# Loops of a fused transformer block written out, with constants for registers

**Profiler page.** The page is one execution under the profiler, slowest core; times in us unless marked ns, Lnnn a source line. Parts: engine busy times, 40 slices in busy tenths (PEclk is TensorE's granted clock), DMA queues, the critical chain, the costliest instruction groups (busy, mean ns, idle before and its releaser), DMA issues. The chain is left out here.

```text
span 2988.9 us, 56615 instructions
## 1 busy us (share of the span) xinstructions
PE 2607.9 (87%) x18392; PEld 1609.4 (54%) x18392; DVE 2186.8 (73%) x3086; ACT 1712.4 (57%) x3167; POOL 583.5 (20%) x1209
## 2 busy tenths in 40 slices
PE   2694799999998998989989999839999969999998
PEld 2583333333333333333333333239999958888887
DVE  5572998888887888888888889036666647777774
ACT  3341277776776777767777777624444425444543
POOL 0111111211121111211111211024434311121111
PEclk7897599999999999998999999869999989999999
DMA  5587313330333033303321330031111000000000
GB/s 99 189 290 167 41 19 55 55 55 18 52 55 55 18 52 56 55 11 59 55 37 29 59 55 13 12 96 60 64 64 57 28 1 15 15 15 21 14 15 22
DMA packets 116442, 160.67 MB, mean 54 GB/s; under 512 B 42123, under 2 KB 75662, under 8 KB 110030
## 3 DMA queue, kind: packets, MB, share of 16 engines
q1 hardware_dynamic: 102206, 152.20, 23.7%
q10 hardware_dynamic: 13968, 5.02, 0.9%
HBM read 94.14 MB, written 61.34 MB: 52 GB/s over the span
## 5 line engine op out<-in xcount | busy, mean ns | idle before, releaser
L998 ACT ACTIVATE prob<-p_score 128x512 f32<-128x512 f32 x2176 | 1141.7, 603 | 516.4 <-PE p_score L1022 513.6
L949 DVE TENSOR_REDUCE part_max<-p_peak 128x2 f32<-128x1024 f32 x896 | 1063.8, 1217 | 214.5 <-PE p_peak L1055 207.2
L1022 PE MATMUL p_score<-q_op,k_op 50*128 50x512 f32 (+3 forms) x2560 | 875.4, 426 | 91.9 <-ACT prob L998 38.4
L1055 PE MATMUL p_peak<-k_op,q_op 48*128 48x512 f32 (+3 forms) x2560 | 885.4, 444 | 13.0 <-DVE part_max L949 11.4
L1022 PEld LDWEIGHTS p_score<-q_op,k_op 50*128 50x128 f32 x2560 | 411.9, 191 | 627.8 <-ACT prob L998 438.0
L1077 PE MATMUL p_out<-prob,v_op 128*32 128x512 f32 (+3 forms) x5120 | 613.5, 562 | 21.8 <-ACT o_t L1004 21.8
L1055 PEld LDWEIGHTS p_peak<-k_op,q_op 48*128 48x128 f32 x2560 | 407.3, 195 | 28.9 <-DVE part_max L949 24.1
L908 POOL TENSOR_SCALAR_AFFINE_SELECT prob<-prob 128x256 f32<-128x256 f32 (+1 forms) x448 | 190.6, 439 | 590.8 <-ACT prob L998 590.7
L1077 PEld LDWEIGHTS p_out<-prob,v_op 128*32 128x32 f32 x5120 | 110.4, 111 | 204.4 <-issue 100.2
L1623 PE MATMUL d_y<-down_half,d_hidden 128*128 128x256 f32 x1536 | 193.2, 286 | 3.5 <-DVE d_hidden L1388 2.6
L1623 PE MATMUL e_y<-down_half,e_hidden 128*128 128x256 f32 x1536 | 192.4, 285 | 2.6 <-DVE e_hidden L1388 2.6
(11 more groups left out here) (142 smaller groups left out, 2699.9 us busy)
## 6 DMA issues: line engine op xcount, KB each, us to landing
q_op<-q_parts SPq DMA_DIRECT2D x96, 256.0 KB, 8.9
k_op<-k_parts SPq DMA_DIRECT2D x96, 256.0 KB, 9.5
q_parts<-a_parts SPq DMA_DIRECT2D x32, 512.0 KB, 3.5
k_parts<-a_parts SPq DMA_DIRECT2D x32, 512.0 KB, 5.2
ctx<-o_t SPq DMA_DIRECT2D x64, 256.0 KB, 3.8
a_x<-in_L_attn_a_x SPq DMA_DIRECT2D x16, 512.0 KB, 5.9
d_x_in<-in_L_attn_a_x SPq DMA_DIRECT2D x16, 512.0 KB, 3.7
d_num<-ctx SPq DMA_DIRECT2D x64, 128.0 KB
```

What stands on the lines that cost most here:

```text
L949: dve.tensor_reduce(part_max[:, g, 2 * p:2 * p + 2, at], tile, AX.X, ALU.max)\
L998: act.activation(prob[:, i % ST.PBUF, par, :], p_s[:, ST.place(z, s, par)], ACT.Exp, scale=SCALE)\
L1022: return pe.matmul(out[:, at:at + n], k_op[z][half(par, ROWS), p, kb * P:(kb + 1) * P], q_op[z][half(par, ROWS), p, q0:q0 + n], start=True ...
L1055: return pe.matmul(bank[:, at:at + n], q_op[y][half(par, PROD), p, q0:q0 + P], k_op[y][half(par, PROD), p, key:key + n], start=start, stop ...
```

**Starting point.**

| what | value |
|---|---|
| time, median of 3 | 2993.25 us (2991.59 to 2994.56) |
| profiled execution, its own time | 2990.36 us |
| profiled execution, span of the profile | 2988.9 us |
| TensorE matmul busy | 2607.9 us, 87% |
| VectorE busy | 2186.8 us, 73% |
| ScalarE busy | 1712.4 us, 57% |
| GpSimd busy | 583.5 us, 20% |
| instructions in the profile | 56,615 |
| mean granted TensorE clock | 0.937 of full speed |

**Task.**

```python
x = x + attention(layernorm(x))      # 4 sequences x 2048 x 256, 16 heads of 16, causal
x = x + ffn(layernorm(x))            # 256 -> 1024 -> 256, butterfly weights, exact GELU
x = x + retention(layernorm(x))      # a decayed running sum along the sequence, three matrices, a gate
x = x + ffn(layernorm(x))            # the same weights again
```

```python
q, k, v = x @ W_q, x @ W_k, x @ W_v               # split in 16 heads of 16
scores = where(causal, -inf, einsum(q, k))
ctx = einsum(softmax(scores / 4), v)
return ctx @ W_o + b_o
```

**Modification.** The loops are replaced by loops of the program that builds the kernel, so every block and every unit has instructions of its own, and its number is a constant. The order of the work, the buffers and the counts waited for are the same.

```diff
@@ project_phase and block_pass: sequences(eng, body)
             for j in range(BPS):
                 body(0, j)
-            with eng.Fori(1, BATCH - 1) as b:
+            for b in range(1, BATCH):
                 for j in range(BPS):
                     body(b, j)
-            for j in range(BPS):
-                body(BATCH - 1, j)
@@ attention_phase: units(eng, step)
             for z in range(2):
                 for s in range(N):
                     step(z, z, s, z > 0, True)
-            with eng.Fori(1, UNITS // 2 - 1) as i:
-                for z in range(2):
-                    for s in range(N):
-                        step(2 * i + z, z, s, True, True)
+            for u in range(2, UNITS - 2):
+                for s in range(N):
+                    step(u, u % 2, s, True, True)
             for z in range(2):
                 for s in range(N):
                     step(UNITS - 2 + z, z, s, True, z == 0)
```

**Estimate beforehand.** Attention was taken as one long chain, a tight ring of TensorE, VectorE and ScalarE where every small delay reaches the end. 2993.25 - 60.7 (twelve units) - 3.5 (projection, second pass) = 2929 us, range 2915 to 2947.

**After the run.** Run time went down by 1.5%.

The changed kernel took 2951.12 us (median of four runs, 2940.1 to 2953.81) beside 2993.9 us for the kernel before (2991.59 to 2996.88). The ratio is 0.985, 95% interval 0.9823 to 0.9876: faster by 43 us, 22 us less than forecast and 4 us outside the range. The profiled execution took 2952.03 us, its span is 2950.3 us, 38.6 us under the span before.

A forecast was written before the change was run, and what follows sets the result against it.

The forecast's parts named there:

- The sum: Whole kernel: 2993.25 us less 60.7 for attention's twelve units and 3.5 for projection and second pass, giving 2929 us.
- Twelve units of 1206.7 us that would take 1146: Attention's twelve looped units, written out at 95.5 us each, would save 60.7 us, all on the path.
- Registers in the waits at about 3.5 us a unit: Attention: registers instead of constants in the waits cost about 3.5 us a unit, 99.0 against 95.4 us.
- A loop turn at 3.5 to 4 us more: Attention: a unit holding a loop turn takes about 3.5 to 4 us more; TensorE's weight loads idle 3.27 us there.
- The first pass, said to gain nothing: First pass: no gain, since looped blocks come every 26.4 us and all sixteen every 26.5 us.
- The 3.5 us for the projection and the second pass: Projection and second pass together: 3.5 us saved, allowing each of their 16 looped blocks a sixteenth of a unit's 3.5 us.
- The strongest way to the other side: Attention: run-once code stalls at all fourteen later units instead of five turns, about 3029 us; slower by over 0.2% given 0.04.

**Why the prediction was wrong.**

The main cause of the measured outcome is a gain of 58.7 us in the twelve middle units of attention (1206.7 to 1148.0 us), of which the last unit gave 26.6 us back because TensorE's clock there fell to half. The prediction had the first part, not the second; without the second the kernel would have come to about 2925 us, inside the range (an estimate, 2951 less 26.6).

- The sum, 2993.25 less 60.7 for the twelve units and 3.5 for the rest: the step that failed is what it left out. It carried the end of attention over unchanged, and that stretch went from 186.4 to 213.0 us, with TensorE at half clock for its last 84.8 us. With 46 more matmuls in the last unit, which nobody reads, the stretch took 185.5 us at clock 0.99, and the kernel 2943.4 us. It is not payment for denser units: more work lifted the clock instead of lowering it. The kernel before had this risk too. Its clock fell in the same unit and came back after 13.7 us (1892.6 to 1906.3), so 186.4 us was the time of one outcome of two; the times and clocks of its other executions suggest that it, too, sometimes gets the worse one.
- Twelve units of 1206.7 us that would take 1146: right in size for the first profile of the change, 1148.0 us, and partly luck. Other executions of the same written-out units took 1164.6 and 1168.6 us, a gain of 38 to 42 us instead of 60.7. The units are on the path, as the prediction said: their 58.7 us, less the 26.6, and 6.5 us elsewhere add up to the 38.6 us by which the span is shorter.
- Registers in the waits at about 3.5 us a unit: too much. The prediction compared a written-out unit of 95.4 us with a looped unit of 99.0 us and put the difference down to registers. The changed kernel's first middle unit, with constants, took 98.6 us as well. Both slow units ran at 0.97 of the full clock. Units without any half clock take 93.6 to 95.1 us written out and 95.4 to 96.1 us looped, so registers cost some 1.3 us a unit, about 16 us in all by this estimate. The rest of the difference went with half clock: in the looped unit 3.4 us of it behind a wait of 1.51 us for the next unit's keys, and 3.4 us near its end.
- A loop turn at 3.5 to 4 us more: too little. Units with a turn took 6.4 us more than other looped units, and four turns fewer, with the registers kept, took 28.9 us off, 7.2 us each. TensorE's branch alone takes 3.4 us (45 ns on ScalarE and GpSimd), and half clock stood behind each of the five turns. A stall of TensorE alone, put five times into the written-out kernel without any loop, cost 3.8 us a unit and had half clock behind it each time; behind the second of them a matmul took 0.76 us instead of 0.48. The two errors of size made up for each other, since the sum went by the whole stretch.
- The first pass, said to gain nothing: right, 398.9 and 398.8 us; TensorE's branch in the passes takes 76 to 238 ns.
- The 3.5 us for the projection and the second pass: measured were 0.9 us ahead of the twelve units and 5.6 us behind attention. In other profiles the written-out remainder behind attention took 1044.4 to 1050.1 us and the looped one 1050.7 and 1051.1, so 5.6 us is the size of its scatter.
- The strongest way to the other side, a stall at every written-out unit because its code runs only once: none is there; three written-out units in a row took 94.1 to 94.6 us.

Turns and registers at these prices make 48 us of the 58.7 (five times 6.4 and twelve times 1.3). The other 11 us were not told apart; the first profile of the change had less half clock in its units than any other here.

Open remains why the clock, once down in the last unit, came back within 13.7 us in one kernel and stayed down to the end of attention in the other, for 84.8 us in one profile and 61 us in a second. TensorE was busy for 80.1 of those 84.8 us. The clock also stayed down for 51.2 us, with TensorE busy throughout, in one profile that had the added matmuls, where only TensorE was written out and the other engines kept their loop.

**What to carry to other kernels.**

Writing a loop out pays where TensorE turns in a dense stream: a turn cost 6 to 7 us here, and a stall of TensorE alone, with the slow clock behind it, 3.8 us. Registers in the waits cost about 1.3 us in a unit of 95 us, and loops whose branch took 0.2 us gave next to nothing. Before a quick written-out stretch is compared with a slow looped one, the half clock in both has to be looked at, or the clock is mistaken for the loop. And a stage in which TensorE runs thin beside another engine can lose its clock whatever was done ahead of it, so a forecast should hold both times of that stage, here 186 and 213 us.

**What the runs showed of the hardware.**

- At the same loop turn TensorE's branch took 3.3 to 4.2 us and that of ScalarE and GpSimd 45 ns; in loops of the passes TensorE's took 76 to 238 ns.
- Waits that have long been fulfilled take 51 ns each on TensorE's queue; 66 of them left the array idle for 2.0 us, and half clock of 3.4 to 13.7 us stood behind each of five such stalls.
- TensorE ran at half clock for 84.8 us while it was busy for 80.1 us of them, and in another run for 51.2 us while it was busy for all of them.
- The same written-out instructions of twelve units took 1148.0, 1164.6 and 1168.6 us in three profiles, at mean clocks of 0.99, 0.98 and 0.98, with TensorE waiting 23.3 us (the quickest) and 35.8 us (the slowest) for the next unit's operands.
